# Working the boundaries between stages inside the expert loops' last groups, splitting a normalisation over two slots, and ranking and scattering half A after attention's last batch

## The chip, the cores and the metric

One NeuronCore of a Trainium2 chip runs the whole program in one launch. The metric is device time in microseconds (us). One execution of each kernel is also recorded by the hardware profiler; all rows shown are from that execution, and their times count from its first instruction. Engines are named as in the profile: PE is TensorE's matmuls, PEld its weight loads, DVE VectorE, ACT ScalarE, POOL GpSimd, SP SyncE, which here only issues DMAs.

## The reference, cut to what matters

There are 4096 tokens (16 sequences of 256) of width 128. Five blocks are added to them in turn, each on the layer norm of what came before:

```
x = x + 0.5 * L0_ffn(layernorm(x))     # 8 experts of 512, argmax picks one for each token, GELU
x = x + L0_attn(layernorm(x))          # causal softmax, 16 heads of 8
x = x + 0.5 * L0_ffn(layernorm(x))     # same weights
x = x + 0.5 * L1_ffn(layernorm(x))     # 32 experts of 64 and 8 null experts, top 6, SiLU gate
x = x + L1_attn(layernorm(x))          # linear attention with decay
x = x + 0.5 * L1_ffn(layernorm(x))     # same weights
```

## The kernel before, in words

Tokens stay in SBUF as 32 tiles of 128 (`X`). The program has four stages, which every engine runs in the same order, each engine with its own hand-written list of instructions. Semaphores tie the lists together (`wait_ge`, `then_inc`). Nothing reorders them: an engine that waits holds everything behind it in its list.

**Expert stage, run twice (n = 0 and 1).** The tokens are split into half A (tiles 0 to 15) and half B. For each half the router's logits are computed, the tokens are ranked by expert on DVE (`route_best`, `route_one`, `route_totals`, `route_before`, `route_tiles`, `route_pos`, `route_experts`, lines 457 to 508, a chain in which each step waits for the one before through `link`), and POOL scatters them, sorted by expert, into DRAM with 16 indirect DMAs (`f0_scatter`, line 530). SP reads the sorted rows back (line 592). Then 12 groups of 512 sorted tokens pass through the experts, 0 to 5 of half A and 6 to 11 of half B: in the loop of `f0_pe` each of four steps is an `up` for the next group (13 matmuls) and a `down` for this one, with GELU on ACT (line 694), its split into two float16 parts on DVE (lines 735, 737) and the outputs on ACT (line 702). After group 5 POOL gathers half A back and adds it to `X` (`f0_gather`, `f0_add`, lines 538, 546) while groups 6 to 11 run; half B's gathers are put into the next stage. `SPLIT_AT` puts the conversion of later weights behind certain groups, among them `wg` behind group 10 of n = 0 (lines 296, 302). Behind the loop of n = 0 stand the preparations of the decay matrix (`la_setup_act`, `la_setup_dve`): three functions on ACT, each with its own table load, between small DVE steps.

**Attention 0** (`at_pe`, `at_act`, `at_dve`, `at_pool`). 16 batches of 256 tokens, pipelined: step b computes batch b's scores while it exponentiates and mixes batch b-1 and projects b+1. A step has eight slots h. Ahead of step 0, `first` normalises batch 0, transposes it (line 1325), and makes Q and K in four rounds through one PSUM bank: `project` on PE, a copy on ACT (line 1556), a combination on DVE (line 1666), then the next `project`. `turn(b + 1)` in slot 1 waits for `at_v` of batch b, the values' copy on ACT (line 1563). From step 7 on, one piece of half A's next router logits is worked in each step (`window`): ACT normalises two tiles twice in slot 5 of the step before (`prepare`, lines 1587, 1589), POOL forms the low part (line 1835), PE transposes the piece in slot 3 (`early_turn`, line 1352, which waits for `ea_lo`). Half A's ranking is spread over steps 14 and 15 (`early_route_a`, `early_route_b`), and its first eight scatters follow POOL's causal masks (lines 1819, 1822) of the last batch, one each.

`finish` runs what is left of batch 15, and chunks 4 and 5 (of 4 tiles) of the second expert run's router are put into it (`p1_turn`, line 388). The stage's end is the chain from the last `mix` (line 1446) through statistics and POOL's `rstd` (line 360) to half B's normalisation, logits and ranking.

**Fused last stage** (`f1_*`). 16 passes of 16 units; a pass takes 512 tokens through all 32 experts. Each pass needs its routing done first: `pre_dve_a`, `pre_dve_b`, `pre_act`, `pre_pe`, `pre_pool`, with an offset `o` from -11 (statistics) over -3 (transpose), -1 (logits), 3 (SiLU), 10 (transposed weights) to 15. The loop starts at unit -27, so that passes 0 and 1 are routed before the first `gates` (line 1129). The linear attention is woven in.

## Time and profile before

| | |
|---|---|
| three runs | 1356.15, 1356.67, 1357.30 us (median 1356.67) |
| the profiled execution | 1357.48 us, its span 1355.7 us |
| granted TensorE clock, mean | 0.949 |
| busy share of the span | PE 85%, PEld 51%, DVE 75%, ACT 52%, POOL 50% |
| chain that ended last, by engine | PE 55%, DVE 24%, issue 9%, ACT 6%, POOL 5% |
| expert run 0 / attention / expert run 1 / last stage begin (first matmul of each) | 0 / about 209 / about 585 / about 726 us |

The busy shares are averages over stages with different limits. The page's slices show where TensorE works little: at the beginning, and at three places that are the boundaries between the stages. A row of a timeline has start, duration, engine, line, operation, what is written and read, and in brackets how long the engine stood idle before it and on whom it waited.

### The profile page before, as it was taken

The page shows a single profiled execution, that of the slowest core. Times are in us where ns is not written, and L with a number is a line of the kernel's source. Part 1 is how long each engine was busy: PE and PEld are TensorE (multiplying, and loading weights), DVE is VectorE, ACT ScalarE, POOL GpSimd, SP SyncE. Part 2 cuts the span into 40 slices and gives each one's busy share as a digit, 9 for nine tenths or more (in the row PEclk, how much of TensorE's full clock was granted, in tenths as well). Part 3 has the DMA queues.
Part 4 walks back from the last instruction along what each step waited for, and adds up shares of the span by engine and source line. Part 5 has one row for each costly group of instructions (what it writes and reads, how often), then busy time and mean ns, then how long its engine had stood idle before and what let it go on. Part 6 is the DMA issues. An engine that isn't in the chain of part 4 may idle for free.

```text
span 1355.7 us, 27551 instructions
## 1 busy us (share of the span) xinstructions
PE 1152.2 (85%) x9496; PEld 685.6 (51%) x9496; DVE 1021.1 (75%) x2476; ACT 710.8 (52%) x1248; POOL 678.7 (50%) x825
## 2 busy tenths in 40 slices
PE   1169985888988888749995889999999999999998
PEld 1157763555655555437773335444554445545443
DVE  6755655787877878355555988888988988888885
ACT  3233442554666665323333556757667576666665
POOL 5750331653433333551151985656665566565664
PEclk9999995898999999559997999999999999999999
DMA  8232320000000000024121633423433334434354
GB/s 252 93 110 64 89 70 1 24 10 2 2 1 1 2 2 1 20 76 116 33 57 43 143 117 106 120 103 108 119 118 111 109 110 121 109 114 114 131 137 107
DMA packets 90753, 107.35 MB, mean 79 GB/s; under 512 B 13806, under 2 KB 54512, under 8 KB 89980
## 3 DMA queue, kind: packets, MB, share of 16 engines
q1 hardware_dynamic: 85944, 93.51, 23.7%
q0 software_dynamic: 4096, 8.40, 2.3%
q10 hardware_dynamic: 580, 3.68, 0.9%
q8 instruction: 82, 1.34, 0.4%
q14 instruction: 51, 0.42, 0.1%
HBM read 88.76 MB, written 16.78 MB: 78 GB/s over the span
## 4 chain that ended last, share of the span: by engine, by line
PE 55%; DVE 24%; issue 9%; ACT 6%; POOL 5%; SPq 0%; DMA 0%; POOLq 0%; DVEq 0%; ACTq 0%
PE PS L1129 5%; PE PS L1131 5%; PE PS L1130 5%; PE PS L639 3%; PE PS L627 3%; DVE R L1268 2%; PE PS L1152 2%; PE PS L1154 2%; PE PS L1153 2%; PE PS L623 2%; DVE R L1666 2%; PE PS L1459 2%; PE PS L629 2%; PE PS L641 2%; DVE PS L1256 2%
## 5 line engine op out<-in xcount | busy, mean ns | idle before, releaser
L1209 POOL TENSOR_TENSOR R<-R 128x512 f16<-128x512 f32 x256 | 297.0, 1161 | 209.1 <-ACT R L1194 208.6
L1194 ACT ACTIVATE R<-R 128x512 f16<-128x512 f32 x256 | 160.6, 627 | 152.5 <-DVE R L1268 151.6
L1256 DVE SCALAR_TENSOR_TENSOR PS<-PS,R 128x512 f32<-128x512 f32 x256 | 177.1, 692 | 69.9 <-PE PS L1131 47.7
L1268 DVE TENSOR_TENSOR R<-PS,R 128x512 f32<-128x512 f32 x256 | 174.3, 681 | 8.1 <-POOL R L1209 5.0
L1188 ACT ACTIVATE R<-PS 128x512 f32<-128x512 f32 x256 | 150.5, 588 | 54.8 <-PE PS L1131 53.2
L1570 ACT ACTIVATE R<-PS 128x768 f32<-128x768 f32 x128 | 103.4, 808 | 51.1 <-PE PS L1429 49.3
L694 ACT ACTIVATE R<-PS 128x512 f32<-128x512 f32 x96 | 57.3, 597 | 134.1 <-PE PS L629 120.6
L538 POOL DMA_INDIRECT R<-sorted_y,pos x64 | 63.3, 989 | 126.4 <-DMA sorted_y<-R 112.1
L1819 POOL TENSOR_TENSOR carrier<-minus_half 128x1 f32<-128x1 f32 x128 | 26.8, 209 | 192.2 <-ACT R L1570 191.7
L1129 PE MATMUL PS<-XH,wu_hi 128*128 128x512 f16 x256 | 97.7, 382 | 21.4 <-DVE R L1268 21.1
L735 DVE CAST R<-R 128x512 f16<-128x512 f32 x96 | 43.4, 452 | 95.5 <-PE PS L641 88.5
L1152 PE MATMUL PS<-R,wd_hi 128*128 128x512 f16 x256 | 97.1, 379 | 2.1 <-POOL R L1209 1.9
L1129 PE MATMUL PS<-XH,wg_hi 128*128 128x512 f16 x256 | 97.6, 381 | 0.0
L1130 PE MATMUL PS<-XL,wg_hi 128*128 128x512 f16 x256 | 97.3, 380 | 0.0
L1130 PE MATMUL PS<-XL,wu_hi 128*128 128x512 f16 x256 | 97.3, 380 | 0.0
L1131 PE MATMUL PS<-XH,wu_lo 128*128 128x512 f16 x256 | 97.3, 380 | 0.0
L1131 PE MATMUL PS<-XH,wg_lo 128*128 128x512 f16 x256 | 97.3, 380 | 0.0
L1153 PE MATMUL PS<-R,wd_hi 128*128 128x512 f16 x256 | 97.0, 379 | 0.0
L1154 PE MATMUL PS<-R,wd_lo 128*128 128x512 f16 x256 | 97.0, 379 | 0.0
L530 POOL DMA_INDIRECT sorted_x<-R,pos x64 | 71.2, 1112 | 33.8 <-DVE pos L502 17.0
L1674 DVE TENSOR_REDUCE R<-PS 128x2 f32<-128x512 f32 x128 | 87.1, 680 | 0.0
L639 PE MATMUL PS<-w_hi,R 128*128 x384 | 83.7, 226 | 0.2
(308 smaller groups left out, 3191.7 us busy)
## 6 DMA issues: line engine op xcount, KB each, us to landing
R<-routed SPq DMA_DIRECT2D x512, 128.0 KB, 3.0
R<-sorted_x SPq DMA_DIRECT2D x12, 512.0 KB, 5.5
sorted_y<-R SPq DMA_DIRECT2D x24, 256.0 KB, 2.3
R<-in_w SPq DMA_DIRECT2D x2, 2048.0 KB, 8.2
sorted_x<-zeros SPq DMA_DIRECT2D x12, 256.0 KB, 4.8
X<-in_x SPq DMA_DIRECT2D x4, 512.0 KB, 5.0
out<-X SPq DMA_DIRECT2D x8, 256.0 KB, 3.1
sorted_x<-R,pos POOLq DMA_INDIRECT x64, 2.2
```

The lines of the kernel that those rows point to most:

```text
L639: pe.matmul(ps, h0_hi[:, k, h], w_hi, start=False, stop=False)
L1129: pe.matmul(PS[:, bank, :], hi[nm][:, w], XH[:, tok], start=True, stop=False)
L1130: pe.matmul(PS[:, bank, :], hi[nm][:, w], XL[:, tok], start=False, stop=False)
L1131: return pe.matmul(PS[:, bank, :], lo[nm][:, w], XH[:, tok], start=False, stop=True)
L1152: pe.matmul(PS[:, ACC, :], hi["wd"][:, w], h_hi[:, j, :], start=k == 0, stop=False)
L1153: pe.matmul(PS[:, ACC, :], hi["wd"][:, w], h_lo[:, j, :], start=False, stop=False)
L1154: pe.matmul(PS[:, ACC, :], lo["wd"][:, w], h_hi[:, j, :], start=False, stop=k == U1 - 1).then_inc(S("f1_down"), 1)
L1188: act.activation(gate[:, u % G_BUF, :], PS[:, u % 2, :], ACT.Silu, scale=INV_A).then_inc(S("f1_act"), 1)
L1194: act.activation(h_hi[:, (u - 1) % H_BUF, :], t2[:, (u - 1) % 2, :], ACT.Copy).then_inc(S("f1_hi"), 1)
L1209: g.tensor_tensor(h_lo[:, u % H_BUF, :], t2[:, u % 2, :], h_hi[:, u % H_BUF, :], ALU.subtract).then_inc(S("f1_lo"), 1)
L1256: v.scalar_tensor_tensor(PS[:, 2 + b, :], PS[:, 2 + b, :], INV_A, gate[:, u % G_BUF, :], ALU.mult, ALU.mult)\
L1268: v.tensor_tensor(t2[:, b, :], PS[:, 2 + b, :], w_rows[:, u % W_BUF, :], ALU.mult).then_inc(S("f1_t2"), 1)
```

## The change

1. **End of expert run 0.** `first` of attention is gone. Three new functions, `side_pe`, `side_act` and `side_dve`, put its work into groups 8 to 11: statistics of tiles 0 to 7 after (8,3), normalisation after (9,3), transposition and the four rounds of Q and K in groups 10 and 11, now through two PSUM banks.
2. **End of expert run 1.** The same functions put the routing of pass 0, and pass 1's up to its first two normalised tiles, into groups 8 to 11. The last stage's loop starts at unit -3. Pass 0's logits use bank 0 and its weights bank 6; buffers in `R` are laid out in another order for that.
3. **Steps 7 to 14 of attention.** `prepare` is split in two parts, in slots 0 and 1 of the same step in which PE needs the piece, with POOL's part in slot 2.
4. **End of attention.** Half A is ranked in `finish` and scattered by `f0_pool`: six scatters, the low parts of chunks 4 and 5, the `rstd` of tiles 24 to 31, then ten scatters.
5. POOL starts adding quarter 0 between the last four gathers.

```
-                for k in range(HALF_T // 2, HALF_T):
+                g.wait_ge(S("f0_pos"), 3)
+                g.wait_ge(S("ea_lo"), PIECES)
+                for k in range(0, HALF_T):
                     f0_scatter(g, n, k)
-                ln_pool(g, s, PARTS - 1)
+                    if k == 5:
+                        p1_low_rows(g, n, HALF_C)
+                        p1_low_rows(g, n, HALF_C + 1)
+                        ln_pool(g, s, PARTS - 1)
...
             for k in range(HALF_T):
                 f0_gather(g, n, k)
-            for quarter in range(2):
-                for piece in range(PART_T // 2):
-                    f0_add(g, n, quarter, piece)
+                if k >= HALF_T - PART_T // 2:
+                    f0_add(g, n, 0, k - (HALF_T - PART_T // 2))
+            for piece in range(PART_T // 2):
+                f0_add(g, n, 1, piece)
...
                     down(g, p, k, e[k])
+                    side_pe(pe, n, g, k)
...
-        FIRST_UNIT = -U1 - 11
+        FIRST_UNIT = -3
...
+                tiles = (2 * i, 2 * i + 1)
+                if part == 0:
...
+                    for k in tiles:
+                        act.activation(xn[:, 1, k % 4, :], ...)
+                else:
+                    for k in tiles:
+                        ins = act.activation(rows[:, k, 0:P], ...)
+                    ins.then_inc(S("ea_xn"), 1)
...
-                    i = prepared(b, h)
-                    if i is not None:
-                        prepare(i)
+                    if h in (0, 1) and window(b, WINDOW_AT) is not None:
+                        prepare(window(b, WINDOW_AT), h)
...
             def finish(b, p):
                 queries(b, p, 1)
-                p1_norm(v, s + 1, 1, HALF_C)
-                p1_norm(v, s + 1, 1, HALF_C + 1)
+                v.wait_ge(S("ea_lg"), PIECES)
+                link(v, v.scalar_tensor_tensor(sc0, lg_raw, ...))
                 divide(b - 1)
+                route_best(v)
+                route_one(v)
                 residual(b - 1)
                 bias_stats(b - 1)
+                p1_norm(v, s + 1, 1, HALF_C)
+                route_totals(v, 2, 6, SEQ)
+                route_before(v)
+                route_tiles(v)
+                route_pos(v, 2)
+                p1_norm(v, s + 1, 1, HALF_C + 1)
+                route_experts(v, 0)
...
+        def side_pe(pe, n, g, k):
+            if n == 0:
+                if (g, k) == (10, 0):
+                    start_turn(pe)
+                elif (g, k) == (10, 3):
+                    start_project(pe, 0)
+                elif g == 11 and k < 3:
+                    start_project(pe, k + 1)
+            elif (g, k) == (10, 1):
+                pre_pe(pe, 0, -3)
+            elif (g, k) == (11, 0):
+                pre_pe(pe, 0, -1)
+            elif (g, k) == (11, 3):
+                pe.wait_ge(S("f0_y"), 4 * GROUPS_T - 1)
+                pre_pe(pe, 0, 10)
...
+                elif (g, k) == (10, 2):
+                    start_low(v)
+                elif g == 11:
+                    loaded(v, "neg_qlo", "neg_klo", "bo0")
+                    for j in range(4):
+                        start_qk(v, j)
+                        if j == 0:
+                            start_norm(v, 1)
+                    f0_stats_dve(v, 0, 0, 1)
...
+            elif (g, k) == (10, 3):
+                pre_dve_b(v, 0, -1)
+            elif g == 11:
...
+                for o in range(1, 13):
+                    pre_dve_a(v, 0, o)
+                    pre_dve_b(v, 0, o)
```

`side_act` holds `start_high` after (10,1), the four copies of `start_qk_high` in group 11, and in run 1 pass 0's normalisation after (10,0), its float16 copy after (10,3), its SiLUs after (11,1) and half of pass 1's normalisation after (11,2).

Three places show how the lists of instructions are moved. First DVE between expert run 0 and attention (`wg_lo` is the weights' split behind group 10, line 1666, now 1900, the combination into Q or K, line 1869, now 1835, the first step of `la_setup_dve`). Before:

```order
L302 SCALAR_TENSOR_TENSOR wg_lo<-stage_b,wg_hi 128x2048
L1869 TENSOR_SCALAR dec<-decay 128x1
...
L1877 SCALAR_TENSOR_TENSOR dec<-dec 128x1
L334 BN_STATS stats<-X 128x6 x8
...
L368 TENSOR_SCALAR xn<-X,mean,rstd 128x128 x2
L1660 TENSOR_TENSOR R<-PS,R 128x256
L1666 SCALAR_TENSOR_TENSOR R<-R,neg_qlo,PS 128x512
```

and now:

```order
L302 SCALAR_TENSOR_TENSOR wg_lo<-stage_b,wg_hi 128x2048
L1900 SCALAR_TENSOR_TENSOR R<-R,neg_qlo,PS 128x512
L368 TENSOR_SCALAR xn<-X,mean,rstd 128x128 x2
L1900 SCALAR_TENSOR_TENSOR R<-R,neg_klo,PS 128x512
L1900 SCALAR_TENSOR_TENSOR R<-R,neg_qlo,PS 128x512
L1900 SCALAR_TENSOR_TENSOR R<-R,neg_klo,PS 128x512
L334 BN_STATS stats<-X 128x6 x8
...
L355 TENSOR_SCALAR ve<-ln_a 128x8
L1835 TENSOR_SCALAR dec<-decay 128x1
```

The four combinations come right behind `wg_lo`, and the decay's steps, on which ACT waits, come behind them and behind the statistics of tiles 8 to 15. Second, DVE in attention's `finish`, from the last queries on. Before:

```order
L1691 TENSOR_TENSOR R<-PS,R 128x512
L368 TENSOR_SCALAR xn<-X,mean,rstd 128x128 x8
L1702 RECIPROCAL R<-PS 128x32
L1704 TENSOR_TENSOR R<-PS,R 128x256
L1710 TENSOR_TENSOR X<-PS,X 128x256
```

and now:

```order
L334 BN_STATS stats<-X 128x6 x2
L368 TENSOR_SCALAR xn<-X,mean,rstd 128x128 x4
L476 COPY tot<-PS 128x128
L477 COPY in_tile<-PS 128x128
...
L501 TENSOR_REDUCE posf<-rk 128x16
L502 CAST pos<-posf 128x16
L368 TENSOR_SCALAR xn<-X,mean,rstd 128x128 x4
L505 TENSOR_TENSOR tmap<-small,tile_no 128x192
```

Chunk 5's normalisation (the second `x4`), for which `p1_turn` on PE waits, now stands behind the ranking's chain. Third, POOL behind the last masks. Before:

```order
L1822 AFFINE_SELECT R<-R 128x4x128
L530 DMA sorted_x<-R,pos 3072x256 x9
L360 TENSOR_TENSOR rstd<-ve,minus_half 128x8
L426 TENSOR_TENSOR R<-xn,R 128x4x128 x2
L530 DMA sorted_x<-R,pos 3072x256 x16
```

and now:

```order
L1795 AFFINE_SELECT R<-R 128x4x128
L530 DMA sorted_x<-R,pos 3072x256 x6
L426 TENSOR_TENSOR R<-xn,R 128x4x128 x2
L360 TENSOR_TENSOR rstd<-ve,minus_half 128x8
L530 DMA sorted_x<-R,pos 3072x256 x10
L426 TENSOR_TENSOR R<-xn,R 128x4x128 x2
L530 DMA sorted_x<-R,pos 3072x256 x16
```

Half A's ten last scatters now stand behind the `rstd`.

## Rows read from the trace of the kernel before

**Rows 1.** The page's slices, 40 of 33.9 us: TensorE's granted clock in tenths

```profile
PEclk9999995898999999559997999999999999999999
```

**Rows 2.** Timeline of TensorE from expert run 0 to attention's batch 1

```profile
199.03 0.23 PE L635 MATMUL PS<-b,ones 128*128 x1
...
200.03 0.22 PE L641 MATMUL PS<-w_lo,R 128*128 x1
...
211.08 0.39 PE L1341 MATMUL PS<-R,wqk_hi 128*128 128x256 f16 x1 [0.99 <-DVE R L1660]
...
212.55 0.42 PE L1344 MATMUL PS<-ones,bqk 128*128 128x256 f16 x1
...
226.32 0.63 PE L1325 MATMUL PS<-ident,xn 128*128 128x128 f32 x2
```

**Rows 3.** Timeline of VectorE over the same boundary

```profile
197.82 2.29 DVE L302 SCALAR_TENSOR_TENSOR wg_lo<-stage_b,wg_hi 128x2048 f16<-128x2048 f32 x1 [1.21 <-ACT wg_hi L296]
...
217.66 1.64 DVE L334 BATCH_NORM_STATS2 stats<-X 128x6 f32<-128x128 f32 x8
...
220.36 0.75 DVE L1666 SCALAR_TENSOR_TENSOR R<-R,neg_qlo,PS 128x512 f16<-128x512 f16 x1
```

**Rows 4.** Timeline of ScalarE over the same boundary

```profile
200.89 1.28 ACT L1881 ACT_TABLE_LOAD   x1
...
205.22 0.61 ACT L1886 ACTIVATE Dm<-steps,dec 128x384 f32<-128x384 f32 x1
...
225.59 0.38 ACT L1563 ACTIVATE V<-PS 128x256 f32<-128x256 f32 x1 [1.91 <-PE PS L1374]
```

**Rows 5.** Timelines of ScalarE, GpSimd and TensorE in steps with a window

```profile
440.55 0.86 ACT L1589 ACTIVATE R<-X,nmr,rstd 128x128 f16<-128x128 f32 x2
...
443.09 0.67 POOL L1835 TENSOR_TENSOR R<-xn,R 128x256 f16<-128x256 f32 x1
...
451.48 0.64 POOL L1822 TENSOR_SCALAR_AFFINE_SELECT R<-R 128x512 f32<-128x512 f32 x1
...
453.66 0.23 PE L1352 MATMUL PS<-ident,R 128*128 128x128 f16 x1 [0.42 <-DVE R L1666]
```

**Rows 6.** Timelines of VectorE and TensorE at the end of attention

```profile
549.75 0.69 DVE L1691 TENSOR_TENSOR R<-PS,R 128x512 f16<-128x512 f32 x1 [0.77 <-PE PS L1414]
...
559.19 1.08 PE L1446 MATMUL PS<-R,V 128*32 128x256 f32 x8
...
570.99 1.08 PE L1446 MATMUL PS<-R,V 128*32 128x256 f32 x8 [3.26 <-POOL R L1822]
```

**Rows 7.** Timeline of VectorE while half B is ranked, alone on the engine

```profile
590.37 0.29 DVE L465 TENSOR_REDUCE m<-sc 128x16 f32<-128x128 f32 x1
...
597.49 0.18 DVE L508 TENSOR_SCALAR expert<-tsum 128x24 int32<-128x24 f32 x1
```

**Rows 8.** Timelines of GpSimd, SyncE and TensorE up to expert run 1's first group

```profile
572.39 0.96 POOL L530 DMA_INDIRECT sorted_x<-R,pos  x1 [0.30 <-issue]
...
582.72 1.68 POOL L360 TENSOR_TENSOR rstd<-ve,minus_half 128x8 f32<-128x8 f32 x1 [0.54 <-DVE ve L355]
...
583.46 2.30 SPq L592 DMA_DIRECT2D R<-sorted_x  x3
...
597.77 0.27 PE L612 MATMUL PS<-ident,R 128*128 128x128 f16 x1 [5.30 <-issue]
```

**Rows 9.** DMA issues, 580 to 620 us: count, size each, time to landing

```profile
R<-sorted_x SPq DMA_DIRECT2D x3, 512.0 KB, 5.4
```

**Rows 10.** Timelines of VectorE and TensorE from expert run 1 to the last stage

```profile
719.44 0.69 DVE L737 TENSOR_TENSOR R<-R 128x512 f16<-128x512 f32 x1
...
728.24 0.21 PE L970 MATMUL PS<-cw_hi,XH 128*128 128x40 f16 x1 [1.42 <-DVE XL L901]
...
735.82 0.29 DVE L879 TENSOR_TENSOR R<-R 128x128 f16<-128x128 f32 x1
...
740.33 0.63 PE L1129 MATMUL PS<-XH,wg_hi 128*128 128x512 f16 x1
```

More of the change, by code:

```diff
@@ L195, in macaron @@
         wT = take([2, CW])
+        w_rows = take([W_BUF, CW])
+        gate = take([G_BUF, CW])
+        yT = take([CW])
+        t2 = take([2, CW])
+        h_hi = take([4, CW], F16)
+        h_lo = take([4, CW], F16)
         x_mul, x_add = (sb(n, [P, TILES]) for n in ("x_mul", "x_add"))
@@ L1200, in f1_pool @@
         def f1_pool(g):
+            for o in range(12, 16):
+                pre_pool(g, 0, o)
             for u in range(FIRST_UNIT, UNITS):
@@ L1291, in is_first, with at_steps @@
             return isinstance(b, int) and b == 0
-        def at_steps(eng, project, step, finish):
-            project(0, 0)
+        def at_steps(step, finish):
             for b in range(BATCH):
@@ L1474, in output @@
                 ins.then_inc(S("at_y"), 1)
-            def first(b, p):
-                turn(b)
-                for j in range(4):
-                    project(b, j)
             def step(b, p, more, mixing, ending):
@@ L1545, in finish @@
                 output(b)
-            at_steps(pe, first, step, finish)
+            at_steps(step, finish)
         def at_act(act):
+            act.wait_ge(S("setup"), SETUP["V9_ones"])
             def split(b):
@@ L1599, in early_lg @@
                                ACT.Copy).then_inc(S("ea_lg"), 1)
-            def first(b, p):
-                act.wait_ge(S("setup"), SETUP["V9_ones"])
-                split(b)
-                for j in range(4):
-                    qk(b, j)
             def step(b, p, more, mixing, ending):
@@ L1643, in finish @@
                 by_feature(b)
-            at_steps(act, first, step, finish)
+            at_steps(step, finish)
         def at_dve(v, s, quarter):
-            quarter(0)
-            ln_ready(v, s, 0)
-            loaded(v, "neg_qlo", "neg_klo", "bo0")
             v.wait_ge(S("setup"), SETUP["Mb"])
@@ L1739, in bias_stats @@
                 tile_stats(v, b * BATCH_T, BATCH_T).then_inc(S("at_stats"), 1)
-            def first(b, p):
-                norm(b)
-                split(b)
-                for j in range(4):
-                    qk(b, p, j)
-                    if j == 0:
-                        norm(b + 1)
-                    elif j == 1:
-                        quarter(1)
             def step(b, p, more, mixing, ending):
@@ L1808, in finish @@
                 bias_stats(b)
-            at_steps(v, first, step, finish)
+            at_steps(step, finish)
             v.wait_ge(S("at_stats"), BATCH)
@@ L1831, in others @@
                     f0_add(g, 0, 2 + h // 4, h % 4)
-                elif prepared(b + 1, h - 1) is not None:
-                    i = prepared(b + 1, h - 1)
+                elif h == 2 and window(b + 1, WINDOW_AT) is not None:
+                    i = window(b + 1, WINDOW_AT)
                     g.wait_ge(S("ea_xn"), i + 1)
@@ new lines, in side_act @@
+        def side_act(act, n, g, k):
+            if n == 0:
+                if (g, k) == (10, 1):
+                    start_high(act)
+                elif g == 11:
+                    start_qk_high(act, k)
+            elif (g, k) == (10, 0):
+                pre_act(act, 0, -4)
+                pre_act(act, 0, -3)
+            elif (g, k) == (10, 3):
+                pre_act(act, 0, -1)
+            elif (g, k) == (11, 1):
+                pre_act(act, 0, 3)
+            elif (g, k) == (11, 2):
+                pre_act(act, 1, -4)
```

166 lines of the change are left out of this document (100 added, 66 removed).

## The prediction, made before the changed kernel ran

> **What bounds the kernel now.** I read the slices first, for places where TensorE does not work at full speed: the granted clock stands at 9 tenths nearly everywhere and drops to 5 to 8 in slices 7, 8, 10, 17, 18 and 22 [rows 1]. Slice 7 (203 to 237 us), slices 17 and 18 (542 to 610) and slice 22 (712 to 746) hold the three boundaries between stages. So the change works where the span is set by chains over several engines and not by TensorE's columns, and each boundary is read as one chain, from the last matmul of the old stage to the first of the new.
>
> *Boundary 1.* TensorE's last `down` is over at 200.25 and batch 1's `turn` starts at 226.32 [rows 2]: 26.1 us of a chain around four rounds through one bank, each `project` at half clock (211.08 to 212.97, 1.9 us) [rows 2], with 2.7 us of statistics on VectorE inside it [rows 3] and the values' copy at its end [rows 4].
>
> *End of attention.* From the last queries (549.75) to the last `mix` (570.99) are 21.2 us; that `mix` waits 3.26 us on GpSimd's mask, which stands among scatters [rows 6]. From there to run 1's first transposition (597.77) are 26.8 us, and TensorE's wait before it is put down to no semaphore that the trace shows: it is its own queue, behind half B's logits, whose ranking goes on to 597.67 [rows 7, 8]. Half A's sorted rows were asked for long before, at 583.46 [rows 8].
>
> *Boundary 3.* Last split on VectorE over at 720.13, logits of pass 0 at 728.24, weights done at 736.11, first `gates` at 740.33 [rows 10].
>
> **Boundary 1, after.** Statistics, normalisation, transposes and the first low part go under groups 8 to 11, where VectorE waits for TensorE between splits. Transposes cost TensorE 0.35 us. VectorE is free behind `wg_lo` at about 200.5 (before 200.11) [rows 3]. Combination 0 takes 0.75 [rows 3], to 201.2. Rounds 2 and 3 still need it, as there are two banks: `project` at full clock 1.0 (half of 1.9), one `down` of 1.2, `project` 1.0 [rows 2], to 204.5; a copy of 0.6 on ScalarE and the last combination, to 205.9. The statistics of tiles 8 to 15 (2.7) [rows 3] come to 208.6, and only then the decay's first step, 0.3. Three functions with their table loads take 4.94 from load to end (200.89 to 205.83) [rows 4]; the first load can run while ScalarE waits, which leaves 3.7, to 212.6. The values' copy (0.38) [rows 4] follows in ScalarE's list, so batch 1's `turn` comes at 213.0: **-13.3**. ScalarE's decay chain has become the limit, hidden before under the rounds. Bounds: -10 if the clock falls while TensorE waits in group 11 (two projects and a `down` double, 3.2); -14.9 if the first steps of the decay overlap the statistics by 1.6.
>
> The Trainium skill, page "ScalarE: Activation LUTs", section "What ACT_TABLE_LOAD costs", gives a switch of function set 2.66 us, 1.28 of load and 1.38 of drain. The trace agrees with the load (1.28) but not with a drain here: 4.94 us for three loads and three functions of 0.2, 0.2 and 0.61 leaves no room for it.
>
> **Steps 7 to 14: 0.** The eight steps keep their work: 0.86 of ScalarE per pair and 0.67 of GpSimd [rows 5]; only the place differs. Now part 2 stands ahead of the third exponential. The mask behind that one ends at 452.12 [rows 5]; later by the pair's 0.86 less some overlap, and with the low part of 0.67 behind it, this gives 453.55. `early_turn` started at 453.66 after waiting for VectorE's combination, 0.42 us [rows 5], so the new wait ends where the old one does. Bounds: +5.4 (0.67 in each of eight steps), and -3 (0.42 in each, if the later combination comes sooner as ScalarE's pair has left slot 5).
>
> **End of attention, after.** Steps 14 and 15 lose half A's ranking. The same chain for half B, alone, takes 7.3 us [rows 7]; its pieces stood between instructions for which TensorE waits at half clock, so I take -7.0 (bounds 0 and -7.3). In `finish` the ranking stands ahead of chunk 5's normalisation, for which `p1_turn` and, behind it on TensorE, the first `mix` wait. That `mix` was 9.4 us behind the queries [rows 6]; with 7.0 of ranking, less what overlapped waits there, I put it at 15. From it to the last one were 11.8 us, 3.26 of them waiting for a mask [rows 6]; without scatters between the masks 8.5. Together 23.5 instead of 21.2; the chunks' shorter list on VectorE gives back some 0.5: +1.8 (22.0 to 24.0).
>
> Then the scatters. GpSimd's pitch is 1.26 us [rows 8]. Six (7.6) and two low parts of four tiles (2.3, an estimate from the 0.67 for two in [rows 5] with no gap hidden) are done before the `rstd` can start, which was 11.7 behind the last `mix` and took 1.68 [rows 8]: 13.4. Ten more scatters take 12.6, to 26.0. SyncE sees the last one land some 1.3 later and issues the loads at 27.3, before at 12.5 [rows 8]; they land in 5.4 [rows 9]: 32.7, against 26.8. Half A's loads become the limit in place of half B's ranking: **+6** (5.9 and rounding). So -7.0 + 1.8 + 6 = **+0.8**; bounds -0.6 (fully overlapped `finish`, 0.4 and a small hurried tail) and +7.8 (the ranking had cost nothing where it stood).
>
> **Boundary 3, after.** Pass 0's transposes cost TensorE 0.8 us before the last split, which ends at 720.9; the low part of `XL` stands behind it (0.7), and the logits start at 722.1 instead of 728.24. From logits to weights were 7.9 us [rows 10], with pass 1's statistics in between, which are now done under groups 9 and 10; I take 6.1 (5.1 to 7.9), to 728.2. From weights to `gates` were 4.2 [rows 10], less two normalisations of 0.4 on ScalarE (pairs of 0.86 in [rows 5]), to 731.6: **-8.8** (-7.0 to -9.9). What covers the SiLU's table load is ScalarE's wait for the last `down`; uncovered it costs 1.28 [rows 4].
>
> GpSimd's additions between the last gathers lie under groups 6 to 11: 0. Code that is now written out for four groups instead of looped: 0, as no row shows TensorE waiting for code.
>
> **Sum.** -13.3 + 0 + 0.8 - 8.8 = -21.3, against the profiled execution's 1357.48 (its span is 1355.70): 1336.2. That execution is 0.8 above the median of the three runs, 1356.67; the forecast for the median is **1335.4**.
>
> **Rivals.**
> (A) *Ranking had cost nothing in steps 14 and 15*, as their pace was set by masks and exponentials. For it: the last `mix` waits on GpSimd [rows 6]. Against it: the pieces stand in VectorE's list ahead of reductions that every step needs. The end of attention is then +7.8, the sum -14.3: 1342.4.
> (B) *Slower: a wait in every windowed step.* GpSimd's low part comes behind its third mask now, `early_turn` holds all that TensorE has behind it, and each of these steps loses the lateness of 0.67 and a fall of the clock. A digit of the granted clock in a slice of 33.9 us is 3.4 us of matmuls [rows 1]. Eight times 4.1 is +32.6; with -21.3 the time is 1368.0. It decides from 3.0 us a step on ((21.3 + 2.7) / 8). Against it: the arrival worked out above, and slices 13 to 16, which hold most of these steps and stand at 9 [rows 1]. The Trainium skill, page "TensorE: Matmul & The Clock Gate", section "HAM oscillation — how this bites in real kernels", describes such a loop, where each pass waits before its matmuls and pays a fall again; no row shows it in these steps so far.
> (C) *The clock stays full to attention's end.* Slices 17 and 18 are at 5 [rows 1]; with shorter steps and no scatters between masks TensorE may never fall. Half of the 8.5 us of mixes saved: -4.3, 1331.1. Against it: the ranking in `finish` makes a new wait.
> (D) *The side work stalls the expert loops, or is not hidden.* Both boundaries then reach their weaker bounds (+3.3 and +1.8): 1340.5. This is inside the range.
> (E) *Each table switch costs about twice its load once it is on the path*: three times 1.28 [rows 4] more at boundary 1, +3.8: 1339.2. The gapless rows from 200.89 to 205.83 speak against it [rows 4]. By the figure of the Trainium skill's page "ScalarE: Activation LUTs", section "What ACT_TABLE_LOAD costs", it would be three times 1.38, 1339.5; the trace does not bear it out so far.
>
> **How the numbers follow.** Forecast 0.67, A 0.13, B 0.04, C 0.08, D 0.06, E 0.02. The weaker bounds of the forecast's own terms (+3.3 at boundary 1, +1.8 at boundary 3, +5.4 in the steps) do not come together; half of them, and A, reach 1346. The better bounds (-1.6, -1.1, -3, and -1.4 at attention's end) reach 1328, which takes in C. Range 1328 to 1346. Differences under 0.2%, 2.7 us, a measurement of this kernel can hardly tell from none. All cases but B are faster by more; I leave 0.03 of the forecast's chance for several weak bounds together, up to nothing gained: faster 0.93, same 0.03, slower 0.04.
>
> **What would show it.** Batch 1's `turn` some 13 us nearer to the last `down` of run 0, and behind the values' copy, which itself stands behind the decay's last function. Windowed steps at the same length, `early_turn` waiting for VectorE as before or for GpSimd by under 0.7. Half A's loads issued about 27 us behind the last `mix`, after ten scatters without a gap, and TensorE's first transposition of run 1 waiting for them. First `gates` about 11 us behind the last split instead of 20. The forecast is wrong if the clock's digits fall where they stood at 9, or if steps 14 and 15 keep their length.

## The result

The changed kernel takes 1335.26 us (median of 1338.69, 1332.60 and 1335.26), 0.9844 of the time before, with a 95% interval of 0.9807 to 0.9881. Measured again beside the experiments it took 1334.81 (five runs, 1332.85 to 1336.50), 0.9845 [0.9826, 0.9864]. The forecast was 1335.4, and 21.4 us were won where 21.3 were forecast. The three executions lie 6 us apart, those of the kernel before only 1.2 (in later series it spread by 4 to 8 us as well), and the profiled one is the slowest. So its rows are compared stretch by stretch, and what differs between executions of one kernel is kept apart from what the change does.

| | before | changed |
|---|---|---|
| profiled execution, span | 1357.48, 1355.7 us | 1338.69, 1336.9 us |
| granted clock, mean | 0.949 | 0.955 |
| busy: PE, PEld, DVE, ACT, POOL | 85, 51, 75, 52, 50% | 86, 51, 77, 53, 51% |
| chain that ended last: PE, DVE, issue, ACT, POOL, DMA | 55, 24, 9, 6, 5, 0% | 55, 26, 8, 5, 3, 1% |

### The profile page after: what moved, and what is told of

It reads as the page before. It is cut to its first block, busy times and chain, and to the rows that moved or that the text cites. A ratio compares the mean times of both kernels' runs of the same rounds, so it can differ in the third digit from the quotient of the medians.

```text
span 1336.9 us, 27551 instructions
## 1 busy us (share of the span) xinstructions
PE 1146.3 (86%) x9496; PEld 683.4 (51%) x9496; DVE 1025.8 (77%) x2476; ACT 710.8 (53%) x1248; POOL 675.6 (51%) x825
## 4 chain that ended last, share of the span: by engine, by line
PE 55%; DVE 26%; issue 8%; ACT 5%; POOL 3%; DMA 1%; SPq 0%; DVEq 0%; POOLq 0%; ACTq 0%
PE PS L1146 5%; PE PS L1148 5%; PE PS L1147 5%; PE PS L648 3%; DVE R L1665 3%; PE PS L636 3%; DVE R L1287 2%; PE PS L1169 2%; PE PS L1171 2%; PE PS L1170 2%; PE PS L1472 2%; PE PS L632 2%; DVE R L1673 2%; PE PS L638 2%; DVE PS L1275 2%
## 5 line engine op out<-in xcount | busy, mean ns | idle before, releaser
L1146 PE MATMUL PS<-XH,wu_hi 128*128 128x512 f16 x256 | 98.4, 384 | 22.3 <-DVE R L1287 21.8
```

What stands on the lines that cost most here:

```text
L1146: pe.matmul(PS[:, bank, :], hi[nm][:, w], XH[:, tok], start=True, stop=False)
```

## The profile after

The page's slices, which answer to [rows 1] (a slice is 33.4 us now):

```profile
PEclk9999998979999999569998999999999999999999
```

Slice 7 (boundary 1) no longer stands at 5; slices 17 and 18 (attention's end) still do, at 5 and 6; slice 22 (boundary 3) is at 8. Slice 9 has fallen from 9 to 7 and slice 10 risen from 8 to 9: both lie in attention's steps 2 to 5, where the clock falls in either kernel, and these steps took 85.5 us before and 85.7 now.

**Boundary 1.** TensorE, VectorE and ScalarE of the changed kernel, in three timelines, which answer to [rows 2 to 4]:

```profile
200.97 0.40 PE L1876 MATMUL PS<-R,wqk_hi 128*128 128x256 f16 x1 [2.21 <-DVE R L1900]
...
213.47 0.69 PE L1338 MATMUL PS<-ident,xn 128*128 128x128 f32 x2 [5.05 <-ACT V L1569]
```

```profile
197.97 2.29 DVE L302 SCALAR_TENSOR_TENSOR wg_lo<-stage_b,wg_hi 128x2048 f16<-128x2048 f32 x1 [1.20 <-ACT wg_hi L296]
...
205.82 0.75 DVE L1900 SCALAR_TENSOR_TENSOR R<-R,neg_klo,PS 128x512 f16<-128x512 f16 x1 [1.54 <-ACT R L1888]
206.48 1.64 DVE L334 BATCH_NORM_STATS2 stats<-X 128x6 f32<-128x128 f32 x8
...
209.09 0.15 DVE L1835 TENSOR_SCALAR dec<-decay 128x1 f32<-128x1 f32 x1
```

```profile
206.53 1.28 ACT L1847 ACT_TABLE_LOAD   x1
209.50 0.20 ACT L1847 ACTIVATE dec<-dec 128x1 f32<-128x1 f32 x1 [1.69 <-DVE dec L1836]
209.72 1.28 ACT L1849 ACT_TABLE_LOAD   x1
...
212.53 0.61 ACT L1852 ACTIVATE Dm<-steps,dec 128x384 f32<-128x384 f32 x1
213.06 0.36 ACT L1569 ACTIVATE V<-PS 128x256 f32<-128x256 f32 x1
```

The `turn` of batch 1 stands at 213.47 instead of 226.32. Read backwards: it waits for the values' copy on ScalarE, which waits in its list behind the decay's last function; that chain began when VectorE came to the decay's first step at 209.09, behind the last combination (to 206.57) and the statistics. Ahead of all that, TensorE waited 2.21 us for the first combination, which stands behind `wg_lo`.

**End of attention.** Rows of five timelines (VectorE, TensorE, GpSimd, SyncE, TensorE), which answer to [rows 6, 8]:

```profile
542.70 1.11 DVE L368 TENSOR_SCALAR xn<-X,mean,rstd 128x128 f32<-128x128 f32 x4
```

```profile
543.88 1.12 PE L388 MATMUL PS<-ident,xn 128*128 128x128 f32 x4 [4.09 <-DVE xn L368]
544.92 1.08 PE L1459 MATMUL PS<-R,V 128*32 128x256 f32 x8
...
553.73 1.08 PE L1459 MATMUL PS<-R,V 128*32 128x256 f32 x8 [0.27 <-POOL R L1795]
...
585.28 0.26 PE L621 MATMUL PS<-ident,R 128*128 128x128 f16 x1 [10.01 <-DMA R<-sorted_x]
```

```profile
553.85 1.06 POOL L530 DMA_INDIRECT sorted_x<-R,pos  x1 [0.17 <-issue]
...
565.47 1.68 POOL L360 TENSOR_TENSOR rstd<-ve,minus_half 128x8 f32<-128x8 f32 x1 [1.94 <-DVE ve L355]
...
578.78 1.01 POOL L530 DMA_INDIRECT sorted_x<-R,pos  x1 [0.30 <-issue]
```

```profile
581.07 2.26 SPq L601 DMA_DIRECT2D R<-sorted_x  x3
```

Chunk 5's normalisation (542.70) stands behind the ranking, and TensorE waits 4.09 us for it ahead of the first `mix`. The wait of 3.26 for a mask ahead of the last `mix` is down to 0.27. Then the ten scatters behind the `rstd` run without a gap, SyncE asks for the rows at 581.07, and TensorE waits 10.01 us for them.

**Boundary 3.** TensorE and VectorE, which answer to [rows 10]:

```profile
707.70 0.19 PE L987 MATMUL PS<-cw_hi,XH 128*128 128x40 f16 x1 [0.54 <-DVE XL L918]
...
717.66 1.09 PE L981 MATMUL PS<-ident,xn 128*128 128x128 f32 x4 [1.70 <-ACT xn L851]
718.54 0.64 PE L1146 MATMUL PS<-XH,wg_hi 128*128 128x512 f16 x1
```

```profile
706.35 0.69 DVE L748 TENSOR_TENSOR R<-R 128x512 f16<-128x512 f32 x1
...
714.51 0.29 DVE L896 TENSOR_TENSOR R<-R 128x128 f16<-128x128 f32 x1
```

Last split over at 707.04, first `gates` at 718.54: 11.5 us instead of 20.2.

The span, stretch by stretch, each from the row that begins it to the row that ends it (the exponentials are ScalarE's, line 1570 before and 1576 now: batch 13's first at 507.36 and 493.34, batch 15's at 548.36 and 529.53):

| stretch | before | changed | difference | forecast |
|---|---|---|---|---|
| start to batch 1's `turn` | 226.3 | 213.5 | -12.8 | -13.3 |
| to batch 13's first exponential | 281.0 | 279.9 | -1.2 | 0 |
| to batch 15's (steps 14 and 15) | 41.0 | 36.2 | -4.8 | -7.0 |
| to the last `mix` | 22.6 | 24.2 | +1.6 | +1.8 |
| to run 1's first transposition | 26.8 | 31.6 | +4.8 | +6 |
| to the last split | 122.4 | 121.8 | -0.6 | +0.8 |
| to the first `gates` | 20.2 | 11.5 | -8.7 | -9.6 |
| to the end | 615.4 | 618.4 | +3.0 | 0 |

Up to the first `gates` that is -21.8 (forecast -21.3); then 3.0 are lost in a stage that the change hardly touches. (In the second execution of the changed kernel that was traced, the first experiment below, the second stretch is -3.4, the third -6.0 and the last +0.3, the others within 0.1 of the table: -25.0 up to the first `gates`.) This row of VectorE shows where, in the timeline of the changed kernel:

```profile
770.58 4.79 DVE L925 TENSOR_TENSOR R<-R 128x160 f32<-128x160 f32 x1
```

It is a product of pass 2's routing; alone on the engine (pass 0's) it takes 0.33. TensorE waits 3.6 us behind it. So the questions were: is that loss chance, what is each part worth by itself, and what limits the three boundaries now.

## Experiments

All kernels start from the changed one. Times are medians of five runs (six with part 2 undone); the ratio is to the kernel before, run on the same chip. Three chips were used, and by the intervals a difference between two of these kernels is uncertain by 3 to 4 us. In this section the last `mix` is counted from its last matmuls (554.2 in the changed kernel), 0.4 us behind the row above.

**The changed kernel again** (no edit).

> The changed kernel once more, unaltered, as the measure for the others. Theory: what its three runs differ by (1332.6 to 1338.7) is chance in the last stage: in the profiled execution pass 1's product on VectorE (128x160) took 4.79 us beside a GpSimd that was never idle, against 1.64 in the kernel before, and TensorE waited 3.6 us there. Then the median is 1333 to 1337, first gates to the end takes 615.4 to 618.4 us, and that product's length varies from execution to execution. Rival: the loss of 3.0 us in the last stage belongs to the change (other alignment of GpSimd's additions); then first gates to the end is 618.4 again, within 0.3, and the product 4.8 again, within 0.3.

1334.81 us, 0.9845 [0.9826, 0.9864]. The same rows of the second execution, VectorE and GpSimd:

```profile
767.47 1.64 DVE L925 TENSOR_TENSOR R<-R 128x160 f32<-128x160 f32 x1
```

```profile
766.35 1.41 POOL L546 TENSOR_TENSOR X<-X,R 128x256 f32<-128x256 f32 x2
767.73 1.15 POOL L1229 TENSOR_TENSOR R<-R 128x512 f16<-128x512 f32 x1
768.85 1.52 POOL L546 TENSOR_TENSOR X<-X,R 128x256 f32<-128x256 f32 x2
```

and GpSimd in the first:

```profile
769.47 1.40 POOL L546 TENSOR_TENSOR X<-X,R 128x256 f32<-128x256 f32 x2
770.84 1.15 POOL L1229 TENSOR_TENSOR R<-R 128x512 f16<-128x512 f32 x1
771.95 1.39 POOL L546 TENSOR_TENSOR X<-X,R 128x256 f32<-128x256 f32 x2
773.32 1.14 POOL L1229 TENSOR_TENSOR R<-R 128x512 f16<-128x512 f32 x1
774.42 1.52 POOL L546 TENSOR_TENSOR X<-X,R 128x256 f32<-128x256 f32 x2
```

The product (pass 2's; the expectation's "pass 1's" is a slip) ends where a pair of additions takes 1.52 instead of 1.40. Taken singly, one addition of that pair takes 0.84 instead of 0.72: the pair's first in the second execution, its second in the first, so the product got in just ahead of it. In the second execution it had missed one boundary between GpSimd's instructions until then, in the first execution five. First gates to the end is 615.7 us here. Over the ten traces with the additions two to a unit (the kernel before among them) the product took 4.78 or 4.79 three times, and then that stretch was 618.4 to 618.5; it took 1.62 to 1.65 seven times, with 615.3 to 615.8. The loss comes and goes with that product and not with the change, as the theory had it.

**Part 1 undone** (`first` put ahead of attention, nothing in run 0's groups):

```
+            first(0, 0)
             at_steps(step, finish)
...
         def side_pe(pe, n, g, k):
+            if n == 0:
+                return
...
```

> Part 1 undone alone: statistics, transposition and the four rounds of Q and K stand ahead of attention again, through one bank. Theory: 12.9 us slower than the changed kernel (the traces have attention's first exponential at 240.2 and 227.4), so about 1348.2; the first exponential at 240 us. Rival: what part 1 gains is partly given back by the clock, which falls in attention's steps 2 to 5 in any case; then it is 8 to 11 us slower, 1343 to 1346.

1345.16 us, 0.9913 [0.9894, 0.9932]: 10.3 us slower than the changed kernel by the medians, 9.2 by the ratios. In the trace the first exponential is back at 240.1, 12.7 later. The time itself lies in the rival's range, its mechanism does not show: from the first exponential to batch 6's are 122.1 and 124.3 us in the two traces with the old boundary, and 120.8 to 125.2 (mean 123.0) in the seven with the new one and the decay in its place, so nothing is given back there. The difference between 12.7 and 10.3 is within what the medians leave uncertain.

**Part 2 undone** (loop from unit -27, pass 0 in the loop):

```
-        FIRST_UNIT = -3
+        FIRST_UNIT = -U1 - 11
...
-            return [(q, u - (q - 1) * U1) for q in (p, p + 1) if 0 < q < len(PASSES)]
+            return [(q, u - (q - 1) * U1) for q in (p, p + 1) if 0 <= q < len(PASSES)]
```

> Part 2 undone alone: pass 0 is routed behind expert run 1 again, from unit -27 on. Theory: 8.7 us slower than the changed kernel (last split on VectorE to first gates is 20.2 us before and 11.5 now), so about 1344.0; last split to first gates 20 us. Rival: the SiLU's weights and GpSimd's work set the start of the last stage as much as the routing, so the stage only waits elsewhere; then under 6 us slower, below 1341.

1341.46 us, 0.9900 [0.9876, 0.9923]: 6.7 us slower by the medians, 7.5 by the ratios. The trace has 20.5 us from the last split to the first gates and 615.5 from there to the end, so the stage loses 9.0 at its start and wins nothing back later. The theory's place and size stand; the times alone would not tell 9 from 6.

**Part 4 undone** (ranking in steps 14 and 15, scatters after the masks, `finish` as before):

```
+                    if b == BATCH - 2:
+                        early_route_a(h)
+                    if b == BATCH - 1:
+                        early_route_b(h)
...
+                elif b == BATCH - 1:
+                    f0_scatter(g, 1, h)
```

> The fourth part undone alone: half A is ranked in steps 14 and 15 again and its first eight scatters follow the last batch's masks. Theory (sum by the traces): steps 14 and 15 gain 4.2 us by the change, the finish loses 1.7, and the stretch from the last mix to expert run 1 loses 4.7, so the part costs 2.2 us: undone 1333.1, with steps of 22 and 18.5 us and TensorE's first transposition of run 1 26.5 us behind the last mix. Rival: with the pair moved by part 3 the ranking is dearer in the steps than before (a fall of the clock in step 14 as well); undone it is 3 us or more slower, 1338 or above.

1332.08 us, 0.9828 [0.9805, 0.9851]: 2.7 us faster than the changed kernel. Against the second trace of the changed kernel, steps 14 and 15 are 5.8 us longer (40.8 and 35.0), the finish 2.4 and the stretch behind the last `mix` 4.8 shorter (26.3 and 31.2). So by the traces this part of the change costs 1.4 us, by the medians 2.7 (2.3 by the ratios), near to the theory's 2.2; that it costs anything at all is not beyond the noise. The rival, 1338 or above, is out.

**Part 3 undone** (both normalisations in slot 5 of the step before).

```
-                    if h in (0, 1) and window(b, WINDOW_AT) is not None:
-                        prepare(window(b, WINDOW_AT), h)
+                    if prepared(b, h) is not None:
+                        prepare(prepared(b, h), 0)
+                        prepare(prepared(b, h), 1)
```

> Part 3 undone alone: both normalisations of a piece in slot 5 of the step before, and the low part behind them. Theory (by the traces): the windowed steps are 20.4 us long with it and 20.1 without, eight of them, so the undone kernel is 2.4 us slower, about 1337.2. Rival (the prediction's 0): the steps' length comes from the ranking's or the clock's other moves, and undone changes nothing: 1334 to 1336, steps of 20.1.

1334.59 us, 0.9848 [0.9834, 0.9861], no difference that these runs can tell. Yet the steps do differ: 20.40 us with the old place, 20.14 with the new, from the first exponential of one batch to the next. TensorE's waits tell why. Before, steps 7 to 15:

```profile
PE PS L1427 <- ACT R L1570: 7.2, 8, 1.0
PE PS L1341 <- DVE R L1666: 5.7, 8, 0.7
PE PS L1352 <- DVE R L1666: 3.3, 8, 0.4
```

and in the changed kernel (us in total, times, longest):

```profile
PE PS L1354 <- DVE R L1665: 5.7, 8, 0.7
PE PS L1427 <- DVE Mb L1683: 4.5, 9, 0.6
PE PS L1365 <- DVE R L1665: 3.3, 8, 0.4
PE PS L1440 <- ACT R L1576: 0.6, 2, 0.4
```

Line numbers have moved: `scores_t`, the transposed scores, is L1427 before and L1440 now, and L1427 is now `maxima`. `early_turn` (L1352, now L1365) waits for VectorE exactly as it did. The wait of `scores_t` for an exponential that the pair held up, 0.9 in each step, has all but gone, and a shorter one of `maxima` for VectorE has come, 0.5 in each. With part 3 undone the first is back and the second nearly gone (`scores_t` is L1443 there):

```profile
PE PS L1443 <- ACT R L1579: 7.4, 9, 1.0
...
PE PS L1430 <- DVE Mb L1688: 0.7, 2, 0.6
```

The steps together are some 2 us shorter with the new place; what ate that gain is tested last.

**The decay's chain early.** Its three functions and VectorE's steps are put into the routing ahead of run 0:

```
+                        if n == 0 and half == 1:
+                            la_exp1_act(act)
                         first_act(act, n, half)
+                        if n == 0 and half == 1:
+                            la_ln_act(act)
...
-                    f0_act(act, n)
                     if n == 0:
                         la_setup_act(act)
+                    f0_act(act, n)
```

> The changed kernel with the decay's chain (three functions on ScalarE with their table loads, five small steps on VectorE) moved to the routing ahead of expert run 0, where ScalarE has 13 us of idle time in front of the first group. Theory: that chain sets batch 1's turn (213.47 in the changed kernel, behind the values' copy); without it the copy comes behind the values' matmuls at 208.4 and the turn at 208.9, so 4.5 us are gained, attention's first exponential stands at about 223 instead of 227.4 and the time is about 1330.3. Rival: TensorE is still held by the statistics or by the copies of Q and K, or the stretch after the turn loses at half clock what the chain gave; then under 2 us, 1333 or above.

1331.79 us, 0.9822 [0.9801, 0.9844], 3.0 less than the changed kernel. The `turn` comes at 209.4, 4.1 us earlier although run 0 itself ended 1.0 later (VectorE's steps lie in its routing). But Exp's table is no longer there from the decay, and the load now stands ahead of the first exponential:

```profile
224.04 1.28 ACT L1576 ACT_TABLE_LOAD   x1
225.33 0.81 ACT L1576 ACTIVATE R<-PS 128x768 f32<-128x768 f32 x1
```

So the chain was the limit, as the prediction had it. But 4.1 at the `turn` are 2.1 at the first exponential. The load explains 0.84 of that: the exponential starts 1.91 behind the start of the last copy of Q and K, where it was 1.07. Another 1.1 goes in the first round behind the `turn` (4.65 to its copy instead of 3.54), as the scores' maxima on VectorE, which had been done under the decay's chain, now stand in the way, and TensorE waits for them:

```profile
211.25 0.23 PE L1405 MATMUL PS<-R 32*128 32x128 f16 x2 [1.37 <-DVE R L1673]
...
212.51 0.28 PE L1354 MATMUL PS<-R,wqk_hi 128*128 128x256 f16 x1 [0.60 <-DVE R L1659]
```

**Scatters in GpSimd's gaps.**

```
+                elif b == BATCH - 1 and h == 3:
+                    for k in range(4):
+                        f0_scatter(g, 1, k)
+                elif b == BATCH - 1 and h == 5:
+                    f0_scatter(g, 1, 4)
...
-                    if k == 5:
+                    if k == 11:
```

> The changed kernel with half A's scatters placed otherwise: four behind the fourth causal mask of the last batch and one behind the sixth, where GpSimd waits 5.7 and 1.5 us for ScalarE, seven behind the last mask, then the rstd, then four. Theory: the loads of half A's rows are what expert run 1 waits for; six scatters fewer behind the rstd bring them 7.5 us forward, the last mix keeps its place (24.6 us behind the last batch's first exponential), first transposition 23.6 us behind it instead of 31.1, time about 1327.3; and VectorE's cast of half B's positions takes 0.17 us instead of 2.49, as GpSimd's low parts no longer run beside it. Rival: the scatters delay the masks and with them the last mix by 2 to 4 us, or half B's ranking on TensorE becomes the bound; then 1330 to 1335.

1330.28 us, 0.9817 [0.9804, 0.9830]: 4.5 us less by the medians (3.8 by the ratios), not 7.5. The last `mix` keeps its place (24.0 us behind batch 15's first exponential). The rows were asked for at 569.91, 20.4 us behind the last `mix` instead of 26.9, but TensorE then waited for half B's ranking, and that had become longer. TensorE, VectorE and GpSimd of this run:

```profile
577.88 0.26 PE L619 MATMUL PS<-ident,R 128*128 128x128 f16 x1 [5.31 <-DVE expert L508]
```

```profile
558.69 1.59 DVE L1712 TENSOR_TENSOR X<-X,bo 128x256 f32<-128x256 f32 x1
...
569.96 1.12 DVE L466 TENSOR_TENSOR eq<-sc,m 128x128 f32<-128x128 f32 x1
```

```profile
557.73 2.26 POOL L426 TENSOR_TENSOR R<-xn,R 128x512 f16<-128x512 f32 x2
...
568.66 2.27 POOL L426 TENSOR_TENSOR R<-xn,R 128x512 f16<-128x512 f32 x2
```

The two instructions take 0.43 and 0.29 where GpSimd leaves them alone; here both end as GpSimd's low parts end (559.99 and 570.93, with VectorE's at 560.28 and 571.08). The cast of half B's positions, 2.49 us beside the low parts in the changed kernel, is back at 0.17.

**All four edits** (with the additions one to a unit, and pass 1's normalisation ahead of the copy of pass 0's weights):

```
-                for i in range(2):
-                    f0_add(g, 1, 2 + (u - HALF_T - 1) // 2, (u - HALF_T - 1) % 2 * 2 + i)
+                f0_add(g, 1, 2 + (u - HALF_T - 1) // 4, (u - HALF_T - 1) % 4)
...
+            pre_act(act, 1, -3)
             pre_act(act, 0, 12)
```

> Decay early and scatters in the gaps, and two small edits: half B's eight additions one to a unit instead of two (units 18 to 25 of the last stage), and the second half of pass 1's normalisation ahead of the copy of pass 0's weights on ScalarE, with its transposes no longer waiting for that copy. Theory: 4.5 and 7.5 us are gained as above and add up; the first gates come 1.6 us nearer to the last split (9.9 instead of 11.5) but the routed rows, which the first products wait for, come no earlier, so that is worth 0.2 to 0.9; pass 2's product does not take over 1.8 us; time about 1322. Rival: the gains overlap because the clock is lost anyway at both boundaries; 1326 or above.

1325.49 us, 0.9782 [0.9764, 0.9800]; 9.3 us less than the changed kernel by the medians, 8.5 by the ratios. The time misses the theory's 1322 and stands just under the rival's 1326, as each edit had won less singly than expected, 7.5 together. In the trace both gains stand about where they stood singly (1.6 us at the first exponential, where it was 2.1, and 2.7 from the last `mix` to the first transposition, where it was 2.8), so nothing shows that they overlap. Pass 2's product takes 0.89 (0.89 to 0.90 in all four traces with the additions one to a unit). The first gates come 9.5 us behind the last split, 2.0 earlier, but from there to the end are 617.4 us, 1.6 to 2.1 more. VectorE now waits for the routed rows, which it did not do at this place in the changed kernel:

```profile
713.09 0.69 DVE L1288 TENSOR_TENSOR R<-PS,R 128x512 f32<-128x512 f32 x1 [1.82 <-DMA R<-routed]
```

They are the next limit of boundary 3, as expected.

**Collisions apart.** Low parts moved between scatters where VectorE reads no two inputs from SBUF, and the wait for half B's experts moved to group 6:

```
-            pe.wait_ge(S("f0_expert"), 2 * n + 2)
+            pe.wait_ge(S("f0_expert"), 2 * n + 1)
...
+                    if k == 8:
+                        p1_low_rows(g, n, HALF_C)
+                        p1_low_rows(g, n, HALF_C + 1)
...
+                    elif k == 14:
+                        p1_low_rows(g, n, CHUNKS - 2)
+                        p1_low_rows(g, n, CHUNKS - 1)
```

> The run with scatters in the gaps, altered in two places: GpSimd's low parts stand behind the ninth and the fifteenth scatter, where VectorE has no instruction that reads two inputs from SBUF (beside them X+bo took 1.59 us instead of 0.43 and the ranking's second step 1.12 instead of 0.29), and TensorE waits for half B's experts ahead of group 6 and no longer ahead of group 0. Theory: half B's ranking held the first transposition (577.88, 28.4 us behind the last mix) although half A's rows had landed at 575.4; the collisions cost 2.0 us, the wait some 2; last mix to last split of run 1 150.7 us with scatters in the gaps, now 146.5; time 4 us under that run, about 1326. Rival: VectorE still ranks half B ahead of run 1's first splits, so the early transposition gains nothing, and only the collisions' 2 us are won: 1328.

1328.04 us, 0.9790 [0.9769, 0.9812]: 2.2 under the run with the scatters in the gaps by the medians and 3.7 by the ratios, which can't tell the rival's 2 from the theory's 4. The traces are nearer to the rival: last `mix` to last split takes 148.2 us instead of 150.7, not 146.5. `X+bo` and the ranking's second step are at 0.42 and 0.29 again. The first transposition comes 25.7 us behind the last `mix` (28.4 there) and waits for the rows again, which the moved low parts brought later (asked for at 577.55, the first of them landed at 581.66); VectorE finishes half B at 582.38. Both chains now end nearly together: TensorE starts 0.7 ahead of what waiting for half B would have allowed.

**The edits together**, with Exp's table loaded at attention's start:

```
             act.wait_ge(S("setup"), SETUP["V9_ones"])
+            act.activation(dec[:, 2:3], dec[:, 1:2], ACT.Exp)
```

> The run with all four edits, with the two edits of the run with collisions apart, and a first Exp of one column at attention's start, so that Exp's table load (1.28 us, ahead of the first exponential at 224.04 in the run with the decay early) falls into ScalarE's idle time. Theory: 1325.5 less 4.2 and 1.2, about 1320. Rival: the edits share a bound (VectorE's ranking, the clock at attention's start), and it is 1323 or above.

1324.46 us, 0.9768 [0.9743, 0.9792]. The rival's case: 1.0 less than all four edits by the medians, 1.9 by the ratios, not 5. The traces say where the parts are: 2.7 less between the last `mix` and the first transposition, and the load out of the way (at 207.04, while ScalarE waits), against 2.2 more in the windowed steps, where the clock fell twice, and the routed rows at boundary 3, for which VectorE waits 2.9 us.

**`wg` split earlier**, on top of that:

```
-        SPLIT_AT = {(0, 1): 3, (0, 4): 4, (0, 7): 5, (0, 10): 6, (1, 2): 7}
+        SPLIT_AT = {(0, 1): 3, (0, 4): 4, (0, 7): 5, (0, 9): 6, (1, 2): 7}
```

> The run above with the split of wg put behind group 9 of expert run 0 instead of group 10. Theory: TensorE's wait of 2.2 us for the first combination (behind wg_lo on VectorE) is what lets the clock fall in group 11 in some executions (half clock from 200.9 on in two traces, not in three others, with attention's second turn at 213.5 and 211.7); without it no half clock from 198 to 206 us, 1 to 2.5 us less than the run above. Rival: the split costs the same one group earlier; within 0.8 us of the run above.

1323.50 us, 0.9763 [0.9743, 0.9782]. In the trace batch 1's turn is at 205.0 instead of 208.9, and the clock does not fall there; the median is only 1.0 lower, which five runs can't tell from nothing. That the wait causes the fall is not shown: the run below keeps the wait of 2.2 us and had no fall either, nor had three others. With the run below it is the fastest version found, 0.9763 of the kernel before and some 11 us under the changed kernel.

**The old place of the pair, on top of the edits together** (part 3 undone again).

> The run c2_best with part 3 undone (both normalisations in slot 5 of the step before). In the traces so far the windowed steps are 20.40 us long with that and 20.14 without, but in the eight traces without it 11 steps were 21.24 or 22.31 us, with a stretch at half clock, against none in the two traces with it. Theory: shorter steps and the clock's falls cancel, so this run is within 1 us of c2_best, with all windowed steps at 20.40. Rival: the falls were chance, and this run is 2 us slower.

1323.51 us, 0.9763 [0.9742, 0.9783], within 1 us. All its windowed steps before the last take 20.40. Over the eleven traces with the pair in slots 0 and 1, 13 of 87 windowed steps took 21.2 to 22.3 us, each with a stretch of half clock; over the three with the pair in slot 5, none of 23. The shorter steps save some 2 us and the falls cost 1.5 on average, which agrees with the theory; the times alone could not show a gain of that size. That the shorter steps provoke the falls is likely by these counts, but not settled: with one fall in seven steps, none in 23 would still come up by chance 2 or 3 times in 100.

**What the parts add up to.** Undone singly, the parts are worth 10.3 and 6.7 us by the medians, nothing and -2.7, in all 14 of the 21.5 won. The uncertainties of four such differences come to some 7 us, so the times alone neither show nor refute that these parts are the whole. The traces do better: 12.7 us at the first exponential, 9.0 at boundary 3 and -1.4 at attention's end are 20.3. Part 5 was not undone by itself; the forecast gave it nothing.

## Why the forecast came out, step by step

That the sum was met to 0.1 us is in part luck: the two traces of the changed kernel are 21.8 and 25.0 us ahead at the first `gates`, and 18.8 and 24.6 at the end. Step by step:

- **Boundary 1: right in mechanism; the size came out by two misses that cancel.** -12.8 for -13.3; combinations over at 206.57 (205.9), decay's first step at 209.09 (208.6), turn at 213.47 (213.0). That the decay's chain had become the limit was shown by moving it. But the profiled execution is one in which the clock fell in group 11 (granted clock 0.5 from 201 to 204), which the sum had left to its weaker bound. In the traces without that fall the four combinations take 4.9 us where I had 5.4, and the turn comes at 211.5 to 211.8, -14.5 to -14.8. The fall costs 1.5 to 1.7 (the combinations take 6.4 to 6.5, the turn comes at 213.3 to 213.6, and at 215.1 in a run whose run 0 was longer), not 3.2.
- **ScalarE's table loads: right.** 209.72 to 213.14 hold two loads and two functions without a gap. The Trainium skill's page "ScalarE: Activation LUTs", section "What ACT_TABLE_LOAD costs", gives 1.38 us of drain with a switch; the trace has none, neither here nor in [rows 4]. Rival E is out.
- **Steps 7 to 14: forecast 0, and the time did not move; but the reasoning missed a term.** I had `early_turn`'s wait right and overlooked that the pair held an exponential for which `scores_t` waits. The steps got 0.26 us shorter, and then the clock fell in some of them, 1.1 us a fall (2.2 in two), one step in seven, not 4.1 in each. Of rival B only the falls are seen; the wait for GpSimd that was to cause them is not. By the letter of the prediction's own sign, digits that fall where they stood at 9, slice 9 would make it wrong; its steps are no longer than before, so the sign was badly chosen.
- **End of attention: right in sign, two sizes off that cancelled.** Steps 14 and 15 lost 4.8 and 6.0 us in two traces, not 7.0: part 3 puts its last pair into the first of them (19.47 with the pair in slot 5, 20.14 without), and in the first trace the clock falls in the second (16.05 instead of 14.90). The finish cost 1.6 in both (1.8 forecast). The tail cost 4.8, not 5.9: I took the median of the three loads' landings, 5.4 [rows 9], where the first transposition needs the first, which starts it 4.2 behind the issue. Together that is +1.6 and +0.4 for the +0.8 forecast; undoing part 4 won back 1.4 by the traces and 2.7 by the medians. Rival A is out, as the ranking cost 5.8 us in the steps.
- **Boundary 3: right in mechanism, 0.8 short.** 11.5 us from the last split, 10.7 forecast; the term from logits to weights, put at 6.1, took 7.1. The table's load was hidden (706.43, while ScalarE waits). I missed that pass 1's transposes, behind a copy on ScalarE, hold the gates by 1.7, and that this costs next to nothing, as the routed rows come later still.
- **Rival C out**: slices 17 and 18 stay at 5 and 6, and the granted clock is 0.50 from 532 to 593.
- **Not foreseen**: the 3.0 us in the last stage, which the range covered by luck.
- **The range**: its upper end is not the sum it names. Half of the weaker bounds, 5.3, and A's 7.0 reach 1347.7, not 1346.

## What to carry to other kernels

Work a boundary as one chain, and ask what stands next in each engine's list once the visible limit is gone: here it was a chain that had been hidden for free, and after that reductions and a table load which that chain had covered. Work that is moved out of a loop is not free where it lands: the ranking cost 5.8 us in its steps, and with its scatters 7.2 behind them. And where VectorE and GpSimd collide in SBUF, place their work apart, as no wait in the lists shows the collision: it shows as an instruction that takes longer.

## What the runs showed of the hardware

Four VectorE instructions here stood still while GpSimd added or subtracted in SBUF. Three read two inputs from SBUF: a product (0.33 us alone, 1.64 or 4.79 beside GpSimd), `X+bo` (0.42 and 1.59) and a step of the ranking (0.29 and 1.12). The fourth casts 128x16 in SBUF: 0.17 alone and 2.49 beside two GpSimd subtractions of 1.16, in all six traces in which the two met. The Trainium skill, page "SBUF — State Buffer", section "SBUF: two separate sides", says that the two engines share one pair of ports, which whoever starts first holds for its whole instruction. The traces agree, and add that the waiting engine need not get the next turn: the 4.79 us span five boundaries between GpSimd's instructions, the 1.64 one. This alone makes a kernel's last stage differ by 3 us from one execution to the next.

The clock falls at other places in each execution of the same program: in two traces of the changed kernel, steps 2 to 5 of attention took 85.7 and 84.5 us, and one windowed step had a fall in one and none in the other.
